# A fused gated cross-attention and quantized FFN block: the one-time work ahead of the first key projection is put in another order

**Trace summary.** The page is one execution under the profiler, slowest core; times in us unless marked ns, Lnnn a source line. Parts: engine busy times, 40 slices in busy tenths (PEclk is TensorE's granted clock), DMA queues, the critical chain, the costliest instruction groups (busy, mean ns, idle before and its releaser), DMA issues.

```text
span 1357.3 us, 31402 instructions
## 1 busy us (share of the span) xinstructions
PE 1229.9 (91%) x9594; PEld 931.8 (69%) x9640; DVE 1079.2 (80%) x2203; ACT 1053.1 (78%) x1742; POOL 659.0 (49%) x724
## 2 busy tenths in 40 slices
PE   2879999999999999999999999983688888999998
PEld 2668787878788878888888888862344435666665
DVE  2787878787878887888788788873599997888887
ACT  4768888888888888888888888872666646787775
POOL 6334554455445554555455545431988832233332
PEclk9989999999999999999999999996799999999999
DMA  3223333333333333343333333422333312454444
GB/s 99 73 86 99 110 109 112 97 106 110 111 97 105 108 111 97 103 112 108 101 101 110 112 102 101 124 71 87 114 119 108 108 47 63 152 158 136 158 140 155
DMA packets 155145, 146.60 MB, mean 108 GB/s; under 512 B 41952, under 2 KB 142560, under 8 KB 155104
## 3 DMA queue, kind: packets, MB, share of 16 engines
q1 hardware_dynamic: 155104, 146.08, 36.0%
HBM read 78.39 MB, written 34.60 MB: 83 GB/s over the span
## 4 chain that ended last, share of the span: by engine, by line
PE 49%; DVE 30%; issue 12%; ACT 5%; POOL 2%; DVEq 1%; DMA 1%; ACTq 0%; SPq 0%; POOLq 0%
PE psum L906 11%; DVE m_neg L1022 10%; DVE q_pair L994 8%; PE psum L935 8%; PE psum L721 6%; PE psum L842 5%; DVE acc_max L1133 5%; PE psum L723 5%; PE psum L722 5%; PE psum L800 4%; PE psum L827 3%; DVE xres L1040 2%; PE psum L828 2%; ACT k_hi_n L572 1%; DVE v_one L1016 1%
## 5 line engine op out<-in xcount | busy, mean ns | idle before, releaser
L1022 DVE TENSOR_REDUCE m_neg<-psum 128x4 f32<-128x480 f32 x512 | 324.2, 654 | 52.7 <-PE psum L800 47.1
L594 ACT ACTIVATE probs<-psum 120x512 f32<-120x512 f32 x512 | 296.7, 593 | 66.5 <-PE psum L828 54.2
L827 PE MATMUL psum<-q_pair,kh_hi 128*120 128x256 f32 x1024 | 282.0, 297 | 2.4 <-ACT probs L594 1.1
L906 PE MATMUL psum<-xqT,w1q 128*128 (+1 forms) x978 | 248.6, 382 | 26.7 <-DVE acc_max L1133 18.3
L828 PE MATMUL psum<-q_max,kh_lo 80*120 80x256 f32 x1024 | 268.4, 284 | 0.0
L800 PE MATMUL psum<-kh_hi,q_pair 128*128 128x480 f32 x512 | 203.9, 399 | 26.4 <-DVE m_neg L1022 25.9
L709 ACT ACTIVATE h_i<-psum,hid_bias,hid_scale 128x512 int16<-128x512 f32 x256 | 178.5, 780 | 55.0 <-PE psum L906 45.2
L827 PEld LDWEIGHTS psum<-q_pair,kh_hi 128*120 128x120 f32 x1024 | 188.5, 184 | 44.0 <-issue 25.3
L828 PEld LDWEIGHTS psum<-q_max,kh_lo 80*120 80x120 f32 x1024 | 187.9, 183 | 9.4
L906 PEld LDWEIGHTS psum<-xqT,w1q 128*128 128x128 bf16 x1024 | 92.0, 98 | 130.1 <-DVE acc_max L1133 28.7
L1133 DVE TENSOR_REDUCE acc_max<-psum 128x1024 f32 (+1 forms) x128 | 151.0, 1222 | 23.3 <-PE psum L906 18.1
(11 more groups left out here) (149 smaller groups left out, 2703.1 us busy)
## 6 DMA issues: line engine op xcount, KB each, us to landing
x_t<-x_dram SPq DMA_DIRECT2D x64, 512.0 KB, 4.1
x_t<-in_x SPq DMA_DIRECT2D x64, 256.0 KB, 2.7
r_rows<-r_dram SPq DMA_DIRECT2D x128, 128.0 KB
x_dram<-xres SPq DMA_DIRECT2D x64, 256.0 KB, 2.2
out<-y_t SPq DMA_DIRECT2D x32, 512.0 KB, 3.2
kh_hi<-k_hi_n SPq DMA_DIRECT2D x256, 60.0 KB, 2.2
od<-od SPq DMA_DIRECT2D x64, 128.0 KB, 2.0
ctx_t<-in_ctx SPq DMA_DIRECT2D x32, 240.0 KB, 4.8
```

The costliest lines, as they stand in the source:

```text
L594: act.activation(probs[0:KEYS, c, hl:hl + 2], bank[B_ST[p % 2]][0:KEYS].rearrange("k (e s) -> k e s", e=2), ACT.Exp, scale=SCALE).then_inc ...
L827: pe.matmul(dst, kh_hi[:, r // 2, h, j, r % 2, c], q_pair[:, r, c, h], start=True, stop=False)
L906: last = pe.matmul(bank[banks + i], w1q[:, c, f * P:(f + 1) * P], xqT[:, c, bass.ds(g * GROUP, GROUP)], start=(c == 0), stop=(c == CH - 1))
L1022: dve.tensor_reduce(m_neg[:, par, t, h:h + 4], bank[B_S[u % 2]][:, 0:HH * KEYS].rearrange("p (h k) -> p h k", h=HH), AX.X, ALU.max, negate ...
```

**Timings so far.**

- time, median of 3 executions: 1362.76 us (1360.53 to 1364.48)
- profiled execution: 1359.13 us, span 1357.3 us, granted clock 0.98
- busy share of the span: PE 91%, DVE 80%, ACT 78%, POOL 49%
- chain that ended last, by engine: PE 49%, DVE 30%, issue 12%, ACT 5%, POOL 2%
- first matmul record (transposition of the first input): 18.81 us from the start of the span
- ACT splits the three weights: from 6.46 us, 2.11 us in all
- DVE: statistics of the first input: from 9.21 us, 0.75 us

**Computes.**

```python
def attention(Q, K, V):
    q, k, v = split(Q @ Wq + bq), split(K @ Wk + bk), split(V @ Wv + bv)
    P = softmax(einsum('bhqd,bhkd->bhqk', q, k) / sqrt(16))
    return merge(einsum('bhqk,bhkd->bhqd', P, v)) @ Wo + bo

x = x + tanh(g_xattn[0]) * attention(layernorm(x), ctx, ctx)
h = relu(quant_linear(layernorm(x), w1, b1))
x = x + tanh(g_ffn[0]) * quant_linear(h, w2, b2)
```

**Modification.** GpSimd writes the small constants (`half`, `eps`, `zero`), the identities and the zeros of the first half of `kh_hi`, then goes into step -2; the low context part follows the first input's normalisation there. `sel` and the zeros of the second half of `kh_hi` come after that, with a second count of `masks_ready`. VectorE takes the first input's statistics ahead of the weight splits, and fills `v_one` in GpSimd's place. ScalarE takes the first context, then the key weight, its half of the first normalised input, the other two weights and the first transposed input; the two copies of `sel` into `kh_lo` come at the end of step -2, behind the first keys' high part.

```diff
--- before.py
+++ after.py
@@ -184,7 +184,7 @@
             sem(n) for n in ("w1_loaded", "w2_loaded", "bias_loaded", "gate_loaded", "ffn_bias_loaded"))
         x_loaded = [sem(f"x_loaded{i}") for i in range(RING)]
         x2_stored = [sem(f"x2_stored{i}") for i in range(RING)]
-        ctx_loaded, kh_zeroed = sem("ctx_loaded"), sem("kh_zeroed")
+        ctx_loaded, kh_zeroed, ones_set = sem("ctx_loaded"), sem("kh_zeroed"), sem("ones_set")
         kh_hi_landed, kh_lo_landed, den_landed, o_moved, r_saved, r_landed = (
             [sem(f"{n}{i}") for i in range(2)]
             for n in ("kh_hi_landed", "kh_lo_landed", "den_landed", "o_moved", "r_saved", "r_landed"))
@@ -307,6 +307,8 @@
             load_column(b2_c, b2, ffn_bias_loaded)
 
             def keys_high_spread(pair, par):
+                if isinstance(pair, int) and pair < 2:
+                    sp.wait_ge(kh_zeroed, pair + 1)
                 sp.wait_ge(k_hi, pair + 1)
                 for j in range(HH):
                     for g in range(2):
@@ -412,23 +414,18 @@
         def _(pool):
             for r in range(RING):
                 pool.sem_inc(x2_stored[r], 16)
+            pool.memset(half[:], -0.5).then_inc(masks, 1)
+            pool.memset(eps[:], LN_EPS).then_inc(masks, 1)
+            pool.memset(zero[:], 0.0).then_inc(masks, 1)
             pool.memset(ident[:], 0.0).then_inc(masks, 1)
             pool.memset(ident_b[:], 0.0).then_inc(masks, 1)
-            pool.memset(sel, 0.0).then_inc(masks, 1)
             pool.memset(ones[:], 1.0).then_inc(masks, 1)
-            pool.memset(kh_hi[:].bitcast(F32), 0.0).then_inc(kh_zeroed, 1)
-            pool.memset(half[:], -0.5).then_inc(masks, 1)
-            pool.memset(v_one[:], 1.0).then_inc(masks, 1)
-            pool.memset(eps[:], LN_EPS).then_inc(masks, 1)
-            pool.memset(zero[:], 0.0).then_inc(masks, 1)
-            pool.wait_ge(masks, 8)
+            pool.wait_ge(masks, 6)
             for m in (ident, ident_b):
                 pool.affine_select(out=m[:], in_=m[:], compare_op=ALU.not_equal, fill=1.0, base=0,
                                    pattern=[[-1, P]], channel_multiplier=1).then_inc(masks, 1)
-
-            pool.affine_select(out=sel, in_=sel, compare_op=ALU.not_equal, fill=1.0, base=-HALF,
-                               pattern=[[-HH, 2], [-1, HH], [-HC, CH], [0, KEYS]], channel_multiplier=1).then_inc(masks, 1)
-            pool.wait_ge(masks, 11)
+            pool.memset(kh_hi[:, 0].bitcast(F32), 0.0).then_inc(kh_zeroed, 1)
+            pool.wait_ge(masks, 8)
             pool.sem_inc(masks_ready, 1)
 
             def residual_base(b, r, turn):
@@ -472,13 +469,23 @@
                 pool.wait_ge(o_hi_b, b + 1)
                 pool.tensor_tensor(o_lo[:], o_f[:], o_hi[:].bitcast(F32), ALU.subtract).then_inc(o_lo_b, 1)
 
-            context_low(0, 0)
+            def larger_constants():
+                pool.memset(sel, 0.0).then_inc(masks, 1)
+                pool.memset(kh_hi[:, 1].bitcast(F32), 0.0).then_inc(kh_zeroed, 1)
+                pool.wait_ge(masks, 9)
+                pool.affine_select(out=sel, in_=sel, compare_op=ALU.not_equal, fill=1.0, base=-HALF,
+                                   pattern=[[-HH, 2], [-1, HH], [-HC, CH], [0, KEYS]], channel_multiplier=1).then_inc(masks, 1)
+                pool.wait_ge(masks, 10)
+                pool.sem_inc(masks_ready, 1)
 
             def step(i, r, turn):
                 par, other = r % 2, 1 - r % 2
                 if exists(i, 2):
                     rstd(i + 2, par)
                     first_normalised(i + 2, par, slot(r, 2))
+                if isinstance(i, int) and i == -2:
+                    context_low(0, 0)
+                    larger_constants()
                 if exists(i, -1):
                     residual_base(i - 1, slot(r, -1), turned(r, turn, -1))
                 if exists(i, -3):
@@ -541,10 +548,6 @@
 
         @block.scalar
         def _(act):
-            for i in (1, 2, 0):
-                act.wait_ge(w_loaded[i], 16)
-                act.activation(w_hi[:, i], w_raw[:, i], ACT.Copy).then_inc(whi, 1)
-
             def context_high(pair, par):
                 act.wait_ge(ctx_loaded, 16 * pair + 16)
                 if later(pair, 2):
@@ -614,12 +617,18 @@
 
             def constant_rows():
 
-                act.wait_ge(masks_ready, 1)
+                act.wait_ge(masks_ready, 2)
                 for par in range(2):
                     act.activation(kh_lo[:, par], sel, ACT.Copy).then_inc(sel_ready, 1)
 
             context_high(0, 0)
-            constant_rows()
+            act.wait_ge(w_loaded[1], 16)
+            act.activation(w_hi[:, 1], w_raw[:, 1], ACT.Copy).then_inc(whi, 1)
+            second_normalised(0, 0, 0)
+            for i in (2, 0):
+                act.wait_ge(w_loaded[i], 16)
+                act.activation(w_hi[:, i], w_raw[:, i], ACT.Copy).then_inc(whi, 1)
+            inputs_high(0)
             act.wait_ge(gate_loaded, 48)
             act.activation(tanh_x[:], g_b[:, 0:1], ACT.Tanh).then_inc(tanhs, 1)
             act.activation(tanh_f[:], g_b[:, 1:2], ACT.Tanh).then_inc(tanhs, 1)
@@ -634,11 +643,11 @@
                 for p in range(PAIRS):
                     if exists(i, -1):
                         exp_pair(i - 1, p)
-                    if p == 1 and exists(i, 2):
+                    if p == 1 and exists(i, 2) and not (isinstance(i, int) and i == -2):
                         second_normalised(i + 2, par, slot(r, 2))
                     if p == 1 and exists(i, -2):
                         heads_kept(i - 2, par, 1, od_second)
-                    if p == 3 and exists(i, 2):
+                    if p == 3 and exists(i, 2) and not (isinstance(i, int) and i == -2):
                         inputs_high(i + 2)
                     if p == 3 and exists(i, 0):
                         for h in range(2):
@@ -651,6 +660,8 @@
                         heads_kept(i - 1, other, 0, od_first)
                 if exists(i, 2) and r % 2 == 0:
                     keys_high(halved(r, turn, 2), r // 2, turn)
+                if isinstance(i, int) and i == -2:
+                    constant_rows()
                 if isinstance(i, int) and i == -1:
                     act.wait_ge(tanhs, 2)
                     act.wait_ge(w_loaded[3], 16)
@@ -1011,6 +1022,8 @@
 
             def values_biased(b, r):
                 dve.wait_ge(v_done, b + 1)
+                if isinstance(b, int) and b == 0:
+                    dve.wait_ge(ones_set, 1)
                 if later(b, 4):
                     dve.wait_ge(pv_done_h, 2 * b - 6)
                 dve.tensor_tensor(v_one[0:KEYS, r, :, :, 0], bank[B_V][0:KEYS, 0:D].rearrange("k (h d) -> k h d", d=DK),
@@ -1051,18 +1064,25 @@
                 dve.tensor_copy(ln2_max[:, bass.ds(b * QT, QT)], x2_max[:, r]).then_inc(ln2_kept, 1)
 
 
-            for k, i in enumerate((1, 2, 0)):
-                dve.wait_ge(whi, k + 1)
-                dve.tensor_tensor(w_lo[:, i], w_raw[:, i], w_hi[:, i].bitcast(F32), ALU.subtract).then_inc(wlo, 1)
+            def first_inputs():
+                statistics(0, 0, 0, 0)
+                dve.wait_ge(ln1_bn_t, QT)
+                aggregate(0, 0)
+                dve.memset(v_one[:], 1.0).then_inc(ones_set, 1)
+                for k, i in enumerate((1, 2, 0)):
+                    dve.wait_ge(whi, k + 1)
+                    dve.tensor_tensor(w_lo[:, i], w_raw[:, i], w_hi[:, i].bitcast(F32), ALU.subtract).then_inc(wlo, 1)
+
+            first_inputs()
 
             def step(i, r, turn):
                 par = r % 2
-                if exists(i, 2):
+                if exists(i, 2) and not (isinstance(i, int) and i == -2):
                     statistics(i + 2, slot(r, 2), turned(r, turn, 2), par)
                     dve.wait_ge(ln1_bn_t, QT * i + 3 * QT)
                 if exists(i, -5):
                     top_kept(i - 5, slot(r, -1))
-                if exists(i, 2):
+                if exists(i, 2) and not (isinstance(i, int) and i == -2):
                     aggregate(i + 2, par)
                 if exists(i, -4):
                     dve.wait_ge(xres_ready, i - 3)
```

**Predicted.** The prediction took GpSimd's queue of fills to bound the start; the key product gained 10 us, selector rows left about 7, carried through the loop unchanged: 1362.8 - 7.3 = 1355.5 us, range 1351.5 to 1359.5.

**Effect.** The edit saved 0.52% of the run time.

The changed kernel takes 1354.52 us (median; 1353.13 to 1355.8) against 1362.76 us (1358.82 to 1364.48) in the same series: ratio 0.9948, 95% interval 0.9933 to 0.9964. It is faster, by 5 to 9 us. A second series, with 23 executions of the kernel before, gives 1356.40 against 1362.46 us, ratio 0.9958 (0.9945 to 0.9971). Both intervals hold a gain of 6 us.

The account below looks back on a forecast made before the run.

Parts of the forecast that it names:

- GpSimd's queue of fills bounds the start: Prologue, first 18 us: the waits are one queue of GpSimd's fills, with statistics already there waiting behind it.
- The key product at 11.4 us: Prologue: with fills moved behind the first input, the first key product starts near 11.4 us, 10 us earlier.
- The first queries at 19.2 us: Prologue: moved GpSimd work ends at 16.4 us, ScalarE's copies take 2.76, so queries start at 19.2, not 26.30 us.
- the selector rows hold the middle: Middle of the prologue: selector rows, now behind the first input, hold it, leaving about 7 us of gain.
- A little more at the second input's transposition: Prologue: slightly over 7 us gained if the second input's normalisation, finished by then on GpSimd, no longer holds its transposition.
- the gain is carried to the end unchanged: Attention loop: every step hangs on the one before, so the prologue's gain reaches the end: 1362.8 - 7.3 = 1355.5.
- The predicted 1355.5 us: Whole kernel: 1362.8 less 7.3 us, range 1351.5 to 1359.5; chance of faster by over 0.3%: 0.78.
- The strongest way to no gain: Prologue: VectorE's fill and splits double 8.0 us of moved GpSimd work; queries no earlier than 26, time 1363; within 0.3%: 0.18.

Follow-up runs that it names:

- the change again: The changed kernel run once more with no edit, beside the kernel before and the variants: 1356.40 us against 1362.46 us, ratio 0.9958.

**Why the prediction was right, and where a step was off.**

The main cause: the attention loop starts about 6 us earlier, because the first normalised input no longer waits behind one-time work, and everything after it hangs on that start. In the traces the first key product moved from 21.40 to 11.85 us, the first queries from 26.30 to 20.80, the sixth pair's keys from 158.77 to 152.67; in a series of runs beside each other the time fell by 6.06 us, from 1362.46 to 1356.40. Five kernels with five different starts (the kernel before, the change and three variants of it) come out in the order of their first queries: these are 0.89, 2.33, 5.77 and 9.15 us earlier than before the change, and the medians 1.64, 3.20, 6.06 and 9.45 us lower.

- **That GpSimd's queue of fills bounds the start** was right, but it is half of it. The first 18 us of the chain were not one queue of GpSimd's, as the prediction read them: the chain leaves GpSimd at 14.44 us for ScalarE's copies of the selector rows, and these held ScalarE's half of the normalised input, which released the first transposition. With GpSimd's fills put back in front (all but that of `v_one`), the first normalisation started at 12.66 in place of 5.88 us and the kernel took 1360.82 us, 1.6 below the kernel before. The prediction said that the statistics were already there and waited. They were, at 10.2 us, but with GpSimd free at 5.9 they would have been late: with ScalarE and VectorE put back to splitting the weights first, GpSimd waited 3.95 us for them and the kernel took 1359.26 us. So the first variant kept 1.6 us of the gain, the second 3.2, and both changes together gave 6.1; in both of these variants the first queries still waited for the selector copies, so neither figure is the price of one queue alone. The prediction took the early statistics as given and had no term for them.
- **The key product at 11.4 us** was right to half a microsecond: 11.85.
- **The first queries at 19.2 us** was the mis-sized term: they came at 20.80. The gain at that place was 5.5 us, not 7. Two sizes failed. GpSimd's moved work ended at 17.33, not 16.4 us: it began later, at 8.83 in place of 8.4 us, and the low context part took 1.72 in place of 1.20 us beside VectorE's weight splits. Of the later beginning 0.30 us came the same way: a step of the first normalisation (`ln_shift`) took 0.49 in place of 0.19 us beside the first of these splits. And the two copies of the selector rows took 3.4 us (17.40 to 20.80), not the 2.76 that stood in the chain of waits; the timeline of the kernel before had 3.50 for the same two, as the chain had put their last 0.65 us down to "issue". A duration is taken from the timeline, not from a piece of the chain. The timeline of the kernel before, 0 to 32 us, with the copies and the second input's transposition:

```profile
14.49 3.50 ACT L619 ACTIVATE kh_lo<-probs 128x1920 fp32r<-128x1920 f32 x2 [5.43 <-POOLq L432]
...
29.91 0.63 PE L788 MATMUL psum<-ident,xn 128*128 128x128 f32 x4 [2.95 <-POOL xn L457]
```

- **That the selector rows hold the middle** was right. With them and the second half of the zeros written later, the rows straight into their place without ScalarE's copies, the queries started at 17.15 us, the second input's transposition 3.15 us earlier, and the kernel took 1353.01 us, 3.4 less than the changed kernel beside it. How much of this is the rows' and how much the zeros' is not shown.
- **A little more at the second input's transposition** was half right. It came 6.44 us earlier (23.47 for 29.91), and GpSimd's half of the normalised input (done at 20.16 us) no longer held it, as forecast; ScalarE's half did, which came behind the first queries, from 22.73 us. TensorE then ran the four transpositions in 1.08 in place of 0.63 us, at a lower granted clock. From the transposition to the query product it took 2.50 in place of 2.04 us, so 5.98 us were left.
- **That the gain is carried to the end unchanged** holds to the sixth pair of keys (6.10 us) and, within a microsecond, to the end of the traces (5.0 us). Behind the sixth pair the traces scatter: from there to the reduction that ends the attention phase it took 785.7 us before, 786.2 after, and 787.4 to 788.9 us in the four traces of the second series (the change again and its three variants), in no order of their starts. They follow roughly the granted clock of the whole span, 0.980 before, 0.975 after, and 0.976 down to 0.971 in the four; whether the clock is the cause was not tested. The profiled execution of the kernel before, at 1359.13 us, is one of its quicker ones, so the two spans alone understate the gain.
- **The predicted 1355.5 us** lies near both medians, 1354.52 and 1356.40. The forecast gain of 7.3 us is above the 6.1 that the second series measured, close to the shift of the starts. The 8.2 us of the first series lie inside the scatter of its five runs before (1358.82 to 1364.48); nothing in the traces adds 2 us behind the start.
- **The strongest way to no gain**, VectorE's work holding up GpSimd's fills to twice their length, did not come, except in small: VectorE's weight splits cost GpSimd 0.8 us, on the low context part and on `ln_shift`. The fills themselves were not held up: the zeros took 3.30 us, the selector fill 1.69 and its mask 1.94, as long as before beside VectorE's work (6.50 for twice the zeros, 1.70, 1.94).

**What to carry to other kernels.**

A software-pipelined kernel whose steps hang on each other pays its prologue in full: list what the first product of the slowest chain takes, on every engine, and put only that in front, since moving it on one engine brings only a part (1.6 or 3.2 of 6.1 us here) while another still has its old queue. Then look for the next place where the moved work meets the chain: here the constants were needed much later than they were written, and writing the selector rows and half the zeros two steps later, without ScalarE's copies, lowered the median by another 3.4 us in the same series.

**What the runs showed of the hardware.**

GpSimd and VectorE held each other up beside VectorE's weight splits. The low context part (GpSimd, two inputs) took 1.72 us beside VectorE's weight splits and 1.20 us without them. Two of those splits together took 2.29 us beside it, where three of them took 2.19 us with nothing of the kind on GpSimd, in the variant with the old orders of ScalarE and VectorE. One of the two took 0.69 us, as alone, and the other 1.69. The timeline of the changed kernel, 8 to 12.2 us:

```profile
8.80 2.29 DVE L1074 TENSOR_TENSOR w_lo<-w_raw,w_hi 128x512 fp32r<-128x512 f32 x2 [1.23 <-ACT w_hi L630]
8.83 1.72 POOL L459 TENSOR_TENSOR ctxT_lo<-ctx_t,ctxT_hi 128x480 fp32r<-128x480 f32 x1
...
10.49 1.69 POOL L473 MEMSET probs<- 128x1920 f32 x1
```

The sizes fit turns rather than a shared slowdown: GpSimd's part began 0.03 us behind the first of the two splits and was held for 0.52 us; the second began at 9.4 us, while GpSimd's part ran, and ended 0.54 us behind it. That is a reading of these rows, not tested further. Where the hold falls moves with small shifts of the start. In a trace of another execution of the same kernel the split of the key weight began at 7.18 in place of 6.88 us and the other two at 8.52 in place of 8.80; there the first normalisation took 1.68 in place of 1.24 us, and the low context part 1.29:

```profile
7.32 1.68 POOL L454 TENSOR_SCALAR xn<-x_t,ln_mv,ln_rs 128x256 f32<-128x256 f32 x1
...
8.52 2.30 DVE L1074 TENSOR_TENSOR w_lo<-w_raw,w_hi 128x512 fp32r<-128x512 f32 x2 [0.64 <-ACT w_hi L630]
8.98 1.29 POOL L459 TENSOR_TENSOR ctxT_lo<-ctx_t,ctxT_hi 128x480 fp32r<-128x480 f32 x1
```

In the changed kernel the selector fill ran beside the end of the splits at its usual 1.69 us. The Trainium skill ("SBUF — State Buffer", section "Who interferes with whom") says that a VectorE instruction with two inputs in SBUF contends with a GpSimd instruction that reads SBUF, and not with one that only writes it; the trace agrees, with 1.72 against 1.20 us for the reader and 1.69 against 1.70 us for the fill.

TensorE's granted clock fell early in every kernel. Stretches of the changed kernel (length us, busy us and count of PE, PEld, DVE, ACT and POOL, granted clock, DMA share, GB/s), two of the kernel before, and two of the kernel with the selector rows and half the zeros written later:

```profile
17.10:23.40 6.30, 0.00 (x0) 0.00 (x0) 1.29 (x6) 5.86 (x7) 2.67 (x6) 0.88 0.32 78
23.40:26.00 2.60, 1.12 (x5) 0.75 (x5) 2.06 (x5) 1.41 (x3) 0.24 (x1) 0.50 0.00 0
26.00:30.00 4.00, 4.00 (x19) 4.00 (x20) 0.82 (x4) 1.97 (x5) 3.41 (x6) 0.50 0.31 80
```

```profile
29.90:31.90 2.00, 0.63 (x4) 0.40 (x4) 1.03 (x3) 1.32 (x3) 0.15 (x1) 1.00 0.30 72
31.90:36.00 4.10, 4.05 (x20) 3.95 (x20) 0.99 (x5) 2.26 (x5) 3.51 (x6) 0.58 0.30 79
```

```profile
17.80:20.30 2.50, 0.01 (x1) 0.01 (x1) 1.60 (x4) 1.84 (x4) 2.11 (x4) 0.99 0.39 96
20.30:22.80 2.50, 1.08 (x4) 0.70 (x4) 1.49 (x4) 1.35 (x3) 0.18 (x1) 0.50 0.27 65
```

After 6.42 us without a matmul the second input's work ran at 0.50, the 1.2 GHz level; before the change, after 2.95 us without one, the same transpositions had 1.00, and the clock fell behind them (0.58 from 31.90 to 36.00 us). The length of the pause alone does not decide it: with the selector rows out of the way TensorE paused for 2.51 us only, and the transpositions had 0.50 and took 1.08 us all the same. What sets the moment of the fall stays open. The slower stretch took back 0.46 us of the gain, from the transposition to the query product (2.50 in place of 2.04 us).
